# A transformer decoder layer on eight cores: who issues and rounds the first weight pieces, and a new order of calls

## What was changed

ScalarE issues the loads of pieces 0 and 2 on its own DMA queue, ahead of its table load; SyncE issues the others. VectorE rounds pieces 3, 5, 7, 9, 11, 13 and 15, with a semaphore of their own, w_part; ScalarE rounds the other 17. TensorE makes 11 products in keep_warm, not 10. The lists of calls of all five engines are ordered anew; below are the beginnings of the lists. The rest of each list holds the same calls as before in places that differ by a few: examples on TensorE are attn_out(0) ahead of qk_proj(6), weighted_values(2) ahead of scores_self(11) and ffn_down(1) behind context_self(15). The end of TensorE's list, from weights_T(30) on, is the same. At the end of the others, ScalarE takes x2_times_steps(2) ahead of hidden_part(11), relu(13) ahead of hidden_part(12), relu(15) ahead of hidden_part(14) and hidden_part(15) ahead of rsqrt_guess(2, 2), and VectorE takes hidden_rest(12) ahead of square(13).

```diff
         vb_loaded, consts_loaded, side_loaded = sem("vb_loaded"), sem("consts_loaded"), sem("side_loaded")
-        w_hi, w_split, consts_set, qb_set = sem("w_hi"), sem("w_split"), sem("consts_set"), sem("qb_set")
+        w_hi, w_part, w_split, consts_set, qb_set = sem("w_hi"), sem("w_part"), sem("w_split"), sem("consts_set"), sem("qb_set")
...
         raw_loaded = [sem(f"raw_loaded{i}") for i in range(len(RAW))]
+        ON_VECTOR = (3, 5, 7, 9, 11, 13, 15)
+        ON_SCALAR = [i for i in range(len(PIECE_ORDER)) if i not in ON_VECTOR]
+
+        def rounded(count):
+            made, own = (ON_VECTOR, w_part) if count - 1 in ON_VECTOR else (ON_SCALAR, w_hi)
+            return own, made.index(count - 1) + 1
+
+        OWN_PIECES = (0, 2)
+
         def piece_count(name):
...
-            first_in(); piece(0); piece(1); piece(2); piece(3); piece(4); value_bias_in(); piece(5); piece(6)
-            piece(7); piece(10); piece(8); piece(11); piece(9); constants_in(); piece(13); x_parts_in(1); piece(12)
-            piece(14); residual_in(0); side_in(); piece(18); piece(15); context_in(0); piece(20); piece(16); piece(22)
-            piece(17); x_parts_in(2); mask_in(0); keys_stacked(0); piece(19); residual_in(1); mask_in(2); piece(21)
...
+            first_in(); piece(1); piece(3); value_bias_in(); piece(4); piece(7); piece(6); piece(14); piece(5)
+            piece(10); piece(8); piece(12); piece(11); piece(9); constants_in(); residual_in(0); piece(13); side_in()
+            mask_in(0); piece(15); context_in(0); piece(16); piece(17); piece(20); x_parts_in(1); x_parts_in(2)
+            piece(18); context_in(1); piece(19); residual_in(1); piece(22); mask_in(1); piece(21); keys_stacked(0)
+            piece(23); queries_stacked(0, 0); queries_stacked(0, 1); context_in(2); x_parts_in(3)
...
                     if g == 0:
-                        last = product3_early(*operands, [(0, 0, w_hi, count), (0, 1, xl_ready, 1), (1, 0, w_split, count)])
+                        last = product3_early(*operands, [(0, 0, *rounded(count)), (0, 1, xl_ready, 1), (1, 0, w_split, count)])
...
-                                              [(0, 0, w_hi, count), (1, 0, xl_ready, 1), (0, 1, w_split, count)])
+                                              [(0, 0, *rounded(count)), (1, 0, xl_ready, 1), (0, 1, w_split, count)])
...
-            keep_warm(10); qk_proj(0); qk_proj(1); v_proj(0); scores_self(0); qk_proj(2); qk_proj(3); v_proj(1)
-            qk_proj(4); scores_self(1); context_self(0); v_proj(2); qk_proj(5); qk_proj(6); scores_self(2); qk_proj(7)
-            context_self(1); v_proj(3); attn_out(0); values_and_times(0); context_self(2); scores_self(3); v_proj(4)
-            attn_out(1); qk_proj(8); qk_proj(9); keys(0); attn_out(2); context_self(3); scores_self(4); v_proj(5)
...
+            keep_warm(11); qk_proj(0); qk_proj(1); v_proj(0); scores_self(0); qk_proj(2); qk_proj(3); v_proj(1)
+            qk_proj(4); scores_self(1); context_self(0); qk_proj(5); v_proj(2); attn_out(0); qk_proj(6)
+            scores_self(2); context_self(1); v_proj(3); qk_proj(7); values_and_times(0); context_self(2)
+            scores_self(3); v_proj(4); attn_out(1); qk_proj(8); qk_proj(9); attn_out(2); keys(0); context_self(3)
...
         @block.scalar
         def _(act):
+            for i in OWN_PIECES:
+                act.dma_start(RAW[SLOT[i]], weights[i]).then_inc(raw_loaded[SLOT[i]], 16)
             act.preload_act_table_set("natural_log_exp_and_others")
...
-            x_part(0); weight_hi(0); weight_hi(1); weight_hi(2); query_bias(); qk_copy(0); weight_hi(3); weight_hi(4)
-            qk_copy(1); weight_hi(5); weight_hi(6); qk_copy(2); weight_hi(7); exponentials_self(0); qk_copy(3)
-            weight_hi(8); weight_hi(9); qk_copy(4); weight_hi(10); weight_hi(11); exponentials_self(1); qk_copy(5)
-            weight_hi(12); context_part(0); weight_hi(13); qk_copy(6); qk_copy(7); exponentials_self(2)
...
+            x_part(0); weight_hi(0); query_bias(); weight_hi(1); qk_copy(0); weight_hi(2); qk_copy(1); weight_hi(4)
+            weight_hi(6); qk_copy(2); exponentials_self(0); qk_copy(3); weight_hi(8); weight_hi(10); weight_hi(12)
+            weight_hi(14); context_part(0); qk_copy(4); exponentials_self(1); qk_copy(5); qk_copy(6); context_part(1)
+            exponentials_self(2); x_part(1); qk_copy(7); values_copy(0); distances(0); exponentials_self(3)
...
+            def weight_part(i):
+                dve.wait_ge(raw_loaded[SLOT[i]], 16 * (USE[i] + 1))
+                dve.tensor_copy(PARTS[i][0], RAW[SLOT[i]]).then_inc(w_part, 1)
+
             def weight_lo(i):
-                dve.wait_ge(w_hi, i + 1)
+                if i in ON_VECTOR:
+                    dve.wait_ge(w_part, ON_VECTOR.index(i) + 1)
+                else:
+                    dve.wait_ge(w_hi, ON_SCALAR.index(i) + 1)
                 dve.tensor_tensor(PARTS[i][1], RAW[SLOT[i]], PARTS[i][0].bitcast(F32), ALU.subtract)\
                    .then_inc(w_split, 1)

...
-            x_rest_first(); weight_lo(0); weight_lo(1); weight_lo(2); weight_lo(3); v_copy(0); maxima_self(0)
-            weight_lo(4); weight_lo(5); weight_lo(6); weight_lo(7); v_copy(1); sums_self(0); weight_lo(8)
-            weight_lo(9); maxima_self(1); weight_lo(10); v_copy(2); weight_lo(11); sums_self(1); weight_lo(12)
-            context_rest(0); weight_lo(13); maxima_self(2); v_copy(3); sums_self(2); context_rest(1); maxima_self(3)
...
+            x_rest_first(); weight_lo(0); weight_part(3); weight_lo(1); weight_lo(2); v_copy(0); weight_lo(3)
+            weight_lo(4); maxima_self(0); weight_part(5); weight_part(7); weight_lo(5); weight_lo(6); weight_lo(7)
+            v_copy(1); sums_self(0); weight_lo(8); maxima_self(1); weight_part(9); weight_part(11); weight_lo(9)
+            context_rest(0); weight_lo(10); weight_lo(11); v_copy(2); weight_lo(12); sums_self(1); weight_part(13)
+            weight_lo(13); maxima_self(2); weight_lo(14); weight_part(15); context_rest(1); v_copy(3); sums_self(2)
...
-            fills(); values_normed(0); values_normed(1); residual_bias(0); deltas(0); deltas(1); values_normed(2)
-            x_rest(1); values_normed(3); values_normed(4); residual_bias(1); values_normed(5); values_normed(6)
...
+            fills(); values_normed(0); values_normed(1); deltas(0); deltas(1); values_normed(2); x_rest(1)
+            values_normed(3); residual_bias(0); values_normed(4); values_normed(5); residual_bias(1); values_normed(6)
             x_rest(2); values_normed(7); weights_normed(0); weights_normed(1); values_normed(8); weights_normed(2)
...
```

More of the change, by code:

```diff
@@ L324, in queries_stacked @@
                     stack_rows(q_stack[:, r], r, q2_lo, q2_hi, (0, 1, 1), q_stacked[jp])
-            first_in(); piece(0); piece(1); piece(2); piece(3); piece(4); value_bias_in(); piece(5); piece(6)
-            piece(7); piece(10); piece(8); piece(11); piece(9); constants_in(); piece(13); x_parts_in(1); piece(12)
-            piece(14); residual_in(0); side_in(); piece(18); piece(15); context_in(0); piece(20); piece(16); piece(22)
-            piece(17); x_parts_in(2); mask_in(0); keys_stacked(0); piece(19); residual_in(1); mask_in(2); piece(21)
[L330 to L333, removed]
+            first_in(); piece(1); piece(3); value_bias_in(); piece(4); piece(7); piece(6); piece(14); piece(5)
[3 more added lines that the diff above has]
+            piece(23); queries_stacked(0, 0); queries_stacked(0, 1); context_in(2); x_parts_in(3)
+            queries_stacked(1, 0); residual_in(2); mask_in(2); queries_stacked(1, 1); keys_stacked(1); context_in(3)
+            keys_stacked(2); queries_stacked(2, 0); mask_in(3); residual_in(3); queries_stacked(2, 1); keys_stacked(3)
+            queries_stacked(3, 0); queries_stacked(3, 1); result_out(0); result_out(2); result_out(1)
             last_result_out(0); last_result_out(1)
@@ L612, in _ @@
[L612 to L616, removed]
@@ new lines, in _ @@
+            qk_proj(4); scores_self(1); context_self(0); qk_proj(5); v_proj(2); attn_out(0); qk_proj(6)
+            scores_self(2); context_self(1); v_proj(3); qk_proj(7); values_and_times(0); context_self(2)
+            scores_self(3); v_proj(4); attn_out(1); qk_proj(8); qk_proj(9); attn_out(2); keys(0); context_self(3)
+            scores_self(4); v_proj(5); attn_out(3); qk_proj(10); qk_proj(11); qk_proj(12); scores_self(5)
+            context_self(4); x1_transposed(0); v_proj(6); qk_proj(13); qk_proj(14); attn_out(4); context_self(5)
@@ new lines, in _ @@
+            scores_self(6); qk_proj(15); v_proj(7); attn_out(5); queries(0); scores_self(7); context_self(6)
+            qk_proj(16); qk_proj(17); attn_out(6); values_and_times(1); scores_x(0); scores_x(1); context_self(7)
+            v_proj(8); scores_self(8); v_proj(9); attn_out(7); weights_T(0); qk_proj(18); scores_x(2); qk_proj(19)
```

(104 more changed lines are left out.)

75 lines of the change are left out of this document (removed).

## What the kernel has to compute

```python
# self-attention, 16 heads of 64
q = jnp.einsum('bsd,hpd->bhsp', x, q_w) + q_b      # k and v alike
attn = jax.nn.softmax(jnp.einsum('bhqp,bhkp->bhqk', q, k) / jnp.sqrt(jnp.float32(P)), axis=2)
out = jnp.einsum('bhqk,bhkp->bqhp', attn, v).reshape(B, S, H * P) @ l_w.T + l_b
x = _layernorm(x + out)
# cross-attention, 16 query heads of 16, 4 key/value heads
scores = q @ k.T * SCALE + time_bias_weight * jnp.log1p(pairwise_delta) + (1.0 - mask) * -1e9
x = _layernorm(x + (softmax(scores) @ v) @ Wo)
# feed-forward
h = jnp.square(jax.nn.relu(jnp.einsum('bsd,fd->bsf', x, W_fc)))
y = jnp.einsum('bsf,df->bsd', h, W_proj)
for _ in range(5):                                 # count spikes of a leaky unit
    mem = 0.9 * mem + y - (mem > 1); spikes += mem > 1
x = _layernorm(x + spikes / 5)
```

## The kernel as it stood

| | before |
|---|---|
| time, median of 3 | 259.75 us (259.37 to 260.02) |
| profiled execution, its time | 260.71 us |
| its span on the slowest core | 258.9 us |
| TensorE (PE) busy | 243.1 us, 94% |
| ScalarE (ACT) busy | 204.1 us, 79% |
| VectorE (DVE) busy | 165.5 us, 64% |
| GpSimd (POOL) busy | 85.2 us, 33% |
| TensorE's granted clock over the span | 0.984 |

### One profiled run, no edit

The page is one execution under the profiler, slowest core; times in us unless marked ns, Lnnn a source line. Parts: engine busy times, 40 slices in busy tenths (PEclk is TensorE's granted clock), DMA queues, the critical chain, the costliest instruction groups (busy, mean ns, idle before and its releaser), DMA issues.

```text
span 258.9 us, 6223 instructions; the slowest of 8 cores (256.2 to 258.9 us)
## 1 busy us (share of the span) xinstructions
PE 243.1 (94%) x2092; PEld 218.3 (84%) x2092; DVE 165.5 (64%) x565; ACT 204.1 (79%) x764; POOL 85.2 (33%) x82
## 2 busy tenths in 40 slices
PE   6899999999999999999999999999999899987970
PEld 6888899899899899798987889889989599867960
DVE  1476625554446764766388726646867876998996
ACT  2768897577777989989699899789999699964531
POOL 7001631014032333235303432744335564643000
PEclk9799999999999999999999999999999999999996
DMA  5996604345025000023332002430013400100021
GB/s 120 331 320 197 203 3 130 70 114 159 1 53 153 3 1 3 0 101 88 94 71 81 4 1 65 105 80 0 4 41 91 105 13 1 42 3 0 3 79 42
DMA packets 11551, 19.23 MB, mean 74 GB/s; under 512 B 2304, under 2 KB 3072, under 8 KB 11520
## 3 DMA queue, kind: packets, MB, share of 16 engines
q1 hardware_dynamic: 11520, 18.83, 26.1%
HBM read 11.48 MB, written 1.05 MB: 48 GB/s over the span
## 4 chain that ended last, share of the span: by engine, by line
PE 71%; DVE 11%; ACT 7%; issue 5%; POOL 3%; DMA 2%; SPq 0%; ACTq 0%; DVEq 0%; POOLq 0%
PE bank_qk L347 13%; PE bank_y L352 12%; PE bank_scores L431 6%; PE bank_pt L347 6%; PE bank_hc L442 5%; PE bank_pt L525 4%; PE bank_hc L347 4%; PE bank_qk L363 3%; PE bank_qk L501 3%; PE bank_scores L516 3%; ACT e_sb L692 2%; PE bank_pv L542 2%; DMA pT<-in_weights 2%; ACT p_sb L746 2%; PE bank_pt L363 2%
## 5 line engine op out<-in xcount | busy, mean ns | idle before, releaser
L1116 POOL TENSOR_TENSOR p_sb<-p_sb,rsum 128x512 f32<-128x512 f32 x32 | 35.3, 1107 | 61.8 <-DVE rsum L958 61.7
L746 ACT ACTIVATE p_sb<-p_sb,negmax 128x128 f32<-128x128 f32 x128 | 49.7, 392 | 2.0 <-DVE negmax L951 1.6
L692 ACT ACTIVATE e_sb<-bank_scores,negmax 128x128 f32<-128x128 f32 x128 | 45.1, 386 | 4.3 <-DVE negmax L883 4.3
L1093 POOL TENSOR_TENSOR vn<-v_sb,rsum 128x512 f32<-128x512 f32 x16 | 17.7, 1106 | 77.2 <-DVE rsum L889 76.2
L951 DVE CUSTOM_DVE_ANT_0 p_sb<-bank_scores,tbias 128x128 f32<-128x128 f32 x128 | 29.2, 285 | 9.5 <-PE bank_pt L525 4.7
L692 ACT ACTIVATION_READ_ACCUMULATOR e_sb<-bank_scores,negmax 128x1 f32 x128 | 28.8, 225 | 0.0
L883 DVE TENSOR_REDUCE negmax<-bank_scores 128x8 f32<-128x1024 f32 x16 | 19.5, 1219 | 13.4 <-PE bank_scores L431 13.4
L746 ACT ACTIVATION_READ_ACCUMULATOR p_sb<-p_sb,negmax 128x1 f32 x128 | 24.3, 190 | 0.0
L753 ACT COPY pT<-bank_pt 128x512 f32<-128x512 f32 x28 | 16.4, 586 | 4.5 <-PE bank_pt L525 4.3
L352 PE MATMUL bank_y<-lw_hi,ctx_lo 128*128 128x256 f32 x64 | 18.8, 294 | 0.0
L431 PE MATMUL bank_scores<-q_sb,k_sb 64*128 64x128 f32 x256 | 18.6, 285 | 0.1
(11 more groups left out here) (220 smaller groups left out, 720.7 us busy)
## 6 DMA issues: line engine op xcount, KB each, us to landing
k_stack<-kz_hi SPq DMA_DIRECT2D x32, 64.0 KB, 2.0
q_stack<-q_hi SPq DMA_DIRECT2D x32, 64.0 KB, 2.0
x<-in_weights SPq DMA_DIRECT2D x6, 256.0 KB, 7.8
pT<-in_weights SPq DMA_DIRECT2D x5, 256.0 KB, 5.4
r_sb<-in_weights SPq DMA_DIRECT2D x5, 256.0 KB, 3.4
h_sb<-in_weights SPq DMA_DIRECT2D x4, 256.0 KB, 6.2
x_res<-in_x SPq DMA_DIRECT2D x4, 256.0 KB, 4.8
c_raw<-in_cT SPq DMA_DIRECT2D x4, 256.0 KB, 3.2
```

What stands on the lines that cost most here:

```text
L692: last = act.activation(e_sb[:, s, hh, b, :], SS[:, hh, s * T + b * P:s * T + (b + 1) * P], ACT.Exp, bias=negmax1[:, hh, s, b:b + 1], accu ...
L746: last = act.activation(p_sb[:, j % 2, h, :], p_sb[:, j % 2, h, :], ACT.Exp, scale=-1.0, bias=negmax2[:, j % 2, h:h + 1], accum_out=sums2[ ...
L1093: pool.tensor_tensor(vn[:, :, :].rearrange("p b (h d) -> p b h d", d=HD), v_sb[:, half, :, unit * D:(unit + 1) * D].rearrange("p b (h d) - ...
L1116: pool.tensor_tensor(p_sb[:, j % 2, :, :], p_sb[:, j % 2, :, :], rsum2[:, j % 2, :].unsqueeze(2).to_broadcast([P, REP, P]), ALU.mult)\
```

## Timing with the edit

New time over old: 1.0101, so slower.

| | before | after |
|---|---|---|
| time, median | 259.88 us | 262.81 us (261.94 to 263.20) |
| ratio, 95% interval | | 1.0101 [1.0070, 1.0132] |
| profiled execution, its time | 260.71 us | 263.16 us |
| span of the slowest core, of the fastest | 258.9, 256.2 us | 261.4, 257.1 us |
| TensorE busy, slowest core | 243.1 us | 242.8 us |

The change made the kernel 1.0% slower. Executions disturbed by a slow clock on one die are left out of every median and mean here. The last row is worked out from the busy time by stretch on each core of the profiled execution: 220 us less TensorE's busy time.

A forecast was written before the change was run, and what follows sets the result against it. The prediction took TensorE to bound the kernel, so gains at the start reach the end almost whole: 1.0 us from the start plus 1.3 us from the clock, 259.75 - 2.3 = 257.4 us, range 255.4 to 259.7 us.

The forecast's parts named there:

- the first product comes at 7.19 us, at 6.2 us after: Start of TensorE: issuing the first weight piece on ScalarE's queue brings the first real product earlier, 1.0 us gained.
- The shared landing near 5 us: Start: activations and first weight piece, issued at about the same time, share the DMA engines and both land near 5 us.
- The clock term: TensorE after the start: a shorter gap keeps the clock at 2.4 GHz with 7 chances in 10, 1.3 us expected.
- The rounding term: Moving seven roundings from ScalarE to the less busy VectorE costs TensorE nothing while it is not idle.
- zero, 1 us either way: New orders of calls on the engines: counted as zero, with an uncertainty of 1 us either way.
- The way to end slower: Two queues delay activations, first product no earlier, clock falls as before, orders open microsecond waits: 260.8 us; 0.13 for slower.

## Afterwards

### Why the prediction was wrong

It forecast 257.4 us, faster; 262.81 us was measured, 1.0% slower. The main cause is the load on ScalarE's own queue. It starts at the same 0.75 us as the load of the activations and delays it, most on one core of each pair of neighbours, and the slowest core sets the time. Put into the kernel before alone, the own queue made it 262.49 us against 260.03 us, ratio 1.0080 [1.0053, 1.0107]. The new orders are a second cause: put in alone for the second half of the execution, they made it 261.69 us against 259.90 us, ratio 1.0068 [1.0034, 1.0102].

- **The start was read from one core and taken for all.** This is the step that failed first: "the first product comes at 7.19 us, at 6.2 us after" used the page of the slowest core. On the other seven cores of the same trace the first product came at 4.96 to 5.80 us already, with 0.17 us of idle time ahead of it at most. There was nearly nothing to gain. A gain on the one late core could have brought the slowest span from 258.9 us to that of the next, 257.6 us, no more. After the change the first product of the slowest core came at 8.46 us.
- **The shared landing near 5 us was the right idea with the wrong consequence.** ScalarE's first rounding, which needs the activations, began at 3.40 to 4.01 us before and at 4.37 to 7.18 us after. That both loads share was foreseen; that the activations, ahead on every core before, would lose, and unequally, was not. In five kernels with the issue at once, the rounding of the activations began by 5.1 us on one core of every pair of neighbours and at 5.2 us or later on the other, 0.6 to 3.0 us apart: in the changed kernel 7.18 against 4.69, 6.92 against 4.37, 5.49 against 4.41, 5.20 against 4.37 us. In the four kernels with all pieces on SyncE's queue and nothing else in ScalarE's way it began at 3.40 to 4.75 us, at most 1.1 us apart. The mean difference of the spans in a pair was 2.8 us with the own queue alone and 0.6 us before.
- **It is the collision in time, not which piece goes first.** With only the third piece on the own queue the time was 262.59 us, ratio 1.0102 [1.0067, 1.0137]. Issued after the activations had landed, the same load left them there at 3.5 to 4.6 us, with no core at 6 or 7 us.
- **The clock term went the other way.** The prediction expected 1.3 us back from a clock that stays at 2.4 GHz. From 7 to 14 us the granted clock was 0.76 on the slowest core before, but 1.00 on the other seven, where a pair of products took 0.40 us, as at full speed; so only one core had much to get back. After, TensorE idled 3.33 us on the slowest core before its first product, and the clock was 0.53, mostly 1.2 GHz. An estimate of the cost there: pairs of products began every 0.43 us, against 0.24 us on core 0 at 2.4 GHz, and eleven such steps from 9.02 to 13.71 us make 2.1 us. The Trainium skill, "TensorE: Matmul & The Clock Gate", Part 1, has the clock set by how busy the engine has recently been; the trace agrees: 0.53 after a gap of 3.33 us, 1.00 on core 0, which had none of that length. The length of the gap alone doesn't decide it: core 3 kept 1.00, with products at full speed, behind a gap of 2.13 us, and the slowest core before fell to 0.76 behind 1.91 us.
- **The rounding term was right.** Seven pieces rounded by VectorE gave a ratio of 1.0002 [0.9974, 1.0029].
- **The orders weren't worth zero.** The step "zero, 1 us either way" was too small. The new second half alone cost 0.68% [0.34%, 1.02%], 1.8 us, and raised TensorE's idle time from 20 to 240 us from 3.75 to 5.08 us in the mean. The waits opened between 180 and 220 us: 0.7 us on ScalarE's copy of transposed weights, 0.6 us on VectorE's maxima, 0.5 us on ScalarE's copy of the cross-attention output. The new first half has a trap as well: VectorE takes the rounding of the fourth piece ahead of the subtraction of the second. With all pieces on SyncE's queue TensorE waited 2.4 us for that on one core; in the changed kernel 0.7 us at most, as the fourth piece is issued earlier there.
- **The way to end slower was named, and priced too low.** The prediction's own rival had both causes, activations delayed by the two queues and new orders that open waits of a microsecond, at 260.8 us, with a chance of 0.13 for any slower outcome. It let the first product come no earlier and the clock fall as before. Measured were a first product 1.3 us later on the slowest core, a longer stretch at 1.2 GHz, and 1.8 us more idle time from 20 to 240 us in the mean of the cores.

The costs don't add up: +0.80% for the own queue alone, +1.00% for the changed kernel with all pieces back on SyncE's queue (262.96 us), +1.01% for the whole change. A part is shown: the wait behind the fourth piece, 0.9 to 2.4 us in the second of these kernels, is small where the own queue is used, and on the slowest core of the changed kernel it was absent. Taking either cause out of the changed kernel gave nothing back, so how its 1.0% divides between them isn't shown. Its late cores are the mark of the own queue: the spans of a pair differ by 2.1 us in the mean, by 1.3 us with all pieces back on SyncE's queue and by 1.0 us with the new second half alone. With the old second half put back it took 263.15 us, ratio 1.0116 [1.0081, 1.0152]. Its fastest core gained 0.7 us, but other waits opened between 20 and 140 us, and the idle time from 20 to 240 us fell only from 5.56 to 5.19 us in the mean. Why its slowest core gained nothing at all stays open. The eleventh warm-up product wasn't tried alone either.

Two passages of the Trainium skill bear on the mechanism. "DMA: Bandwidth & Descriptors", section "Issuing engines are not separate DMA queues", says that loads issued by different engines run on the same 16 DMA engines and interleave; the trace agrees, with the activations' 264 KB landing 6.4 us after their issue on the slowest core against 2.9 us before. "HBM Reference", "Specifications (TRN2)", says that the two cores of a domain share its bandwidth; that one core of a pair loses while its neighbour doesn't agrees with a shared path, but no run here measured that path by itself, and why the loss is so uneven isn't shown.

### What to carry to other kernels

Look at the start of every core before pricing a start: the page shows the slowest one, and its late start may be an accident that the other cores don't share. The second issuing engine brought no bandwidth here: with it alone the cores moved 168 GB/s in the mean over the first 7 us, against 166 GB/s before. What it issues beside the one load that everything waits for comes out of that load, so issue the critical load alone and first, and put others behind it. A new order of calls has to be priced by the waits that it opens on all engines. An order can also fit one sequence of arrivals only: the same new order waited up to 0.7 us for the fourth piece with the own queue, and up to 2.4 us without it.

### What the runs showed of the hardware that was not expected

- A single load of 256 KB on a second queue, issued at the same time, moved the slowest core's span from 258.3 to 261.0 us in the mean, and split each pair of neighbouring cores. Over ten executions with two pieces there, the spans of the two cores of a pair had a correlation of -0.77; in 27 executions of the kernel before it was 0.16.
- The issue written behind ScalarE's table load was carried out at 0.78 us against 0.75 us, while the table load ran from 0.74 us for 1.28 us: the order in the program gave no delay.
- A load on the second queue, issued at 4.24 us behind an already filled first queue, landed 8 us later. That is no property of the second queue: on the same core loads of 256 KB issued on the first queue at 4.00 and 4.82 us took 9.7 and 9.1 us.
- The granted clock can read 1.00 over a stretch in which the products run at the slow level. With one piece on the own queue, core 2 idled 3.01 us, its row from 7 to 14 us shows 1.00, and its pairs of products took 0.63 us, against 0.40 us at full speed.
